# Two transformer layers over 32 graphs on one core: two loads move from SyncE's DMA queue to ScalarE's, and the order tables of five engines are rewritten with them

## The edit

`load_bias` and `load_rows` leave SP's table and become stages of ACT's, issued on ACT's own DMA queue with the same waits. Both are issued while a layer-0 unit is attended, for the graph two units on: the bias behind `exps` of step 0, the rows ahead of `qk_high` of block 1. The five tables are written anew. On SP, quadrant 3 now goes ahead of the store. On PE, ACT, DVE and POOL most steps keep their places around the loop (the tables begin at another step), and some change places with neighbours.

```diff
@@ SP
-                    (stack_quadrant, attend, 3), (load_rows, norm, 0), (load_bias, project, 0),
-                    (move_blocks, attend, 0), (move_blocks, attend, 3), (move_blocks, attend, 2),
-                    (stack_quadrant, project, 0), (stack_quadrant, project, 1), (move_blocks, attend, 1),
-                    (stack_quadrant, project, 2), (store, output, 0),
+                    (stack_quadrant, project, 1), (move_blocks, attend, 1), (stack_quadrant, project, 2),
+                    (stack_quadrant, project, 3), (store, output, 0), (move_blocks, project, 2),
+                    (move_blocks, project, 3), (move_blocks, project, 0), (stack_quadrant, norm, 0),
@@ ACT
+            def load_bias(u, _=0):
+                if u.t >= GRAPHS:
+                    act.wait_ge(neg_done, Unit(max(2 * (u.t - GRAPHS) + 2, 3), UNITS).count(2 * HEADS, 2 * HEADS))
+                act.dma_start(bias[u.t % GRAPHS][:, :, :],
+                               adj[u.t].rearrange("(i p) k -> p i k", p=P)
+                               ).then_inc(bias_loaded[u.t % GRAPHS], 16)
+
+            def load_rows(u, _=0):
+
+                act.wait_ge(stored[u.t % GRAPHS], 16 * (u.t // GRAPHS))
+                act.dma_start(rows_of(u)[:, :, :],
+                               x[u.t].rearrange("(i p) c -> p i c", p=P)
+                               ).then_inc(rows_loaded[u.t % GRAPHS], 16)
...
+                    (load_bias, norm, 0), (exps, attend, 1), (copy_probT, output, 10), (copy_probT, output, 11),
...
+                    (load_rows, norm, 0), (qk_high, project, 1), (copy_probT, attend, 4), (exps, attend, 6),
@@ DVE
+                    (turn_blocks, attend, 0), (turn_blocks, attend, 1), (turn_blocks, attend, 2),
+                    (negate_scores, attend, 4), (turn_blocks, attend, 3), (scale_heads, output, 0),
@@ PE
+                    (transposes, attend, 8), (transposes, attend, 9), (transpose_rows, norm, 0),
+                    (scores, project, 0), (transpose_rows, norm, 1), (transpose_shares, attend, 0),
```

More of the change, by code:

```diff
@@ L356, in slot @@
                 for stage, u, i in (
[L357 to L362, removed]
+                    (add_rest, output, 1), (add_half, output, 8), (add_half, output, 9), (add_half, output, 10),
+                    (invert_deviation, project, 0), (add_half, output, 11), (add_rest, output, 2),
+                    (add_output_bias, attend, 0), (add_half, attend, 0), (add_half, attend, 1),
+                    (add_half, attend, 2), (add_half, attend, 3), (add_rest, attend, 0), (add_half, attend, 4),
+                    (split_heads, output, 0), (add_half, attend, 5), (split_heads, output, 1), (add_half, attend, 6),
+                    (add_half, attend, 7),
                 ):
@@ L457, in slot @@
                 for stage, u, i in (
[L458 to L465, removed]
-                ):
-                    if u is not None and (stage not in (normalise, rows_high) or u.k > 0):
+                    (copy_probT, output, 6), (copy_probT, output, 7), (exps, output, 10), (spread_shares, output, 0),
+                    (exps, output, 11), (normalise, project, 0), (normalise, project, 1), (copy_probT, output, 8),
+                    (rows_high, project, 0), (rows_high, project, 1), (copy_probT, output, 9), (exps, attend, 0),
+                    (load_bias, norm, 0), (exps, attend, 1), (copy_probT, output, 10), (copy_probT, output, 11),
+                    (exps, attend, 2), (copy_sharesT, output, 0), (exps, attend, 3), (spread_shares, output, 1),
+                    (exps, attend, 4), (qk_high, project, 0), (exps, attend, 5), (copy_sharesT, output, 1),
+                    (load_rows, norm, 0), (qk_high, project, 1), (copy_probT, attend, 4), (exps, attend, 6),
+                    (qk_high, project, 2), (exps, attend, 7), (copy_probT, attend, 5), (exps, attend, 8),
+                    (exps, attend, 9),
+                ):
+                    if u is not None and stage in (load_bias, load_rows):
+                        if u.layer == 0 and u.k > 1:
+                            stage(u, i)
+                    elif u is not None and (stage not in (normalise, rows_high) or u.k > 0):
                         stage(u, i)
@@ L619, in slot @@
                     (find_share, attend, 1), (result, output, 1), (statistics, norm, 1), (mean, norm, 0),
+                    (mean, norm, 1), (negate_scores, attend, 11), (add_value_bias, project, 0),
+                    (shift_rows, norm, 0), (add_value_bias, project, 1), (negate_scores, project, 0),
                 ):
```

24 lines of the change are left out of this document (9 added, 15 removed).

## What the kernel has to compute

```python
h = jnp.maximum(_layernorm(x), 0.0)
q, k, v = h @ Wq.T, h @ Wk.T, h @ Wv.T + bv            # 12 heads of 32
scores = q @ k.T * 384 ** -0.5 + bias                   # layer 0: adj + adj, layer 1: adj
p = softmax(where(any(scores != 0), scores, -inf))      # nan_to_num behind it
x = x + (p @ v) @ Wo.T + bo
```

## Baseline

| | |
|---|---|
| time, median of 3 runs (lowest, highest) | 1577.4 us (1576.16, 1578.65) |
| the profiled execution: its own time, its span | 1577.92 us, 1576.1 us |
| PE, PEld busy share | 97%, 90% |
| DVE, ACT, POOL busy share | 87%, 86%, 83% |
| granted TensorE clock | 0.992 of full speed |
| DMA: 260.22 MB, mean rate | 165 GB/s |

### Its profile

The page is one execution under the profiler, slowest core; times in us unless marked ns, Lnnn a source line. Parts: engine busy times, 40 slices in busy tenths (PEclk is TensorE's granted clock), DMA queues, the critical chain, the costliest instruction groups (busy, mean ns, idle before and its releaser), DMA issues.

```text
span 1576.1 us, 45924 instructions
## 1 busy us (share of the span) xinstructions
PE 1524.9 (97%) x13184; PEld 1410.8 (90%) x13184; DVE 1372.9 (87%) x5190; ACT 1361.3 (86%) x4297; POOL 1314.7 (83%) x1673
## 2 busy tenths in 40 slices
PE   5999999999999999999999999999999999999996
PEld 5899899999899989899998998998999998998995
DVE  5899888989898988899888898888899888988984
ACT  5899888889888988898988898888898888888985
POOL 3788788888888888888888888888888888888885
PEclk9999999999999999999999999999999999999998
DMA  8667677777677776777776776777767777767763
GB/s 243 140 155 170 161 173 158 164 174 168 154 173 161 163 172 162 171 163 166 169 171 161 173 160 163 176 160 163 182 153 168 172 166 166 177 153 174 168 137 97
DMA packets 132538, 260.22 MB, mean 165 GB/s; under 512 B 30400, under 2 KB 58560, under 8 KB 132288
## 3 DMA queue, kind: packets, MB, share of 16 engines
q1 hardware_dynamic: 132288, 257.28, 71.3%
HBM read 26.48 MB, written 12.58 MB: 25 GB/s over the span
## 4 chain that ended last, share of the span: by engine, by line
PE 62%; SPq 21%; DMA 8%; issue 3%; DVE 3%; ACT 2%; POOL 0%; ACTq 0%; POOLq 0%; DVEq 0%
PE misc_bank L711 17%; SPq L242 11%; PE misc_bank L758 10%; PE probT_bank L652 10%; SPq L232 9%; PE misc_bank L730 9%; PE score_bank L640 8%; DMA stack<-split_qk 7%; PE values_bank L660 4%; PE values_bank L669 2%; PE misc_bank L691 2%; PE values_bank L746 2%; DVE split_qk L512 1%; ACT split_qk L435 1%; ACT prob L389 1%
## 5 line engine op out<-in xcount | busy, mean ns | idle before, releaser
L389 ACT ACTIVATE prob<-neg,guard 128x256 f32<-128x256 f32 x1536 | 765.4, 510 | 52.8 <-DVE guard L535 52.2
L535 DVE CUSTOM_DVE_ANT_0 neg<-score_bank,bias 128x256 f32<-128x256 f32 x1536 | 570.7, 415 | 55.2 <-PE score_bank L640 50.6
L308 POOL TENSOR_TENSOR half<-neg 128x256 f32<-128x256 f32 x768 | 549.7, 736 | 24.4 <-DVE guard L535 5.7
L640 PE MATMUL score_bank<-stack 96*128 96x256 f32 x1536 | 333.1, 306 | 5.8 <-DMA stack<-split_qk 4.3
L389 ACT ACTIVATION_READ_ACCUMULATOR prob<-neg,guard 128x1 f32 x1536 | 308.3, 201 | 0.0
L401 ACT ACTIVATE probT<-probT_bank 128x512 f32<-128x512 f32 x512 | 295.3, 592 | 5.9 <-PE probT_bank L652 5.9
L652 PE MATMUL probT_bank<-identity,prob 128*128 128x128 f32 x2048 | 290.7, 274 | 1.2 <-ACT probT L401 1.2
L640 PEld LDWEIGHTS score_bank<-stack 96*128 96x128 f32 x1536 | 234.9, 191 | 33.9 <-issue 25.5
L313 POOL TENSOR_TENSOR half<-half 128x512 f32<-128x512 f32 x192 | 246.7, 1285 | 15.1
L652 PEld LDWEIGHTS probT_bank<-identity,prob 128*128 128x128 f32 x2048 | 238.4, 141 | 9.6 <-ACT prob L389 1.4
L435 ACT ACTIVATE split_qk<-misc_bank 128x512 fp32r<-128x512 f32 x192 | 113.4, 591 | 106.5 <-DMA stack<-split_qk 88.8
(11 more groups left out here) (92 smaller groups left out, 3956.3 us busy)
## 6 DMA issues: line engine op xcount, KB each, us to landing
stack<-split_qk SPq DMA_DIRECT2D x768, 192.0 KB, 3.7
moved<-blocks SPq DMA_DIRECT2D x1024, 64.0 KB, 2.0
rows<-x SPq DMA_DIRECT2D x32, 384.0 KB, 4.8
out<-rows SPq DMA_DIRECT2D x32, 384.0 KB, 4.7
bias<-adj SPq DMA_DIRECT2D x32, 256.0 KB, 4.4
neg<-w0q SPq DMA_DIRECT2D x1, 576.0 KB, 4.3
prob<-w0k SPq DMA_DIRECT2D x1, 576.0 KB, 7.2
probT<-w0v SPq DMA_DIRECT2D x1, 576.0 KB, 8.2
```

The source lines that it names most:

```text
L308: nc.gpsimd.tensor_tensor(half[:, step % GROUP, :, :], n[:, :, 0:N // 2], n[:, :, N // 2:N], ALU.add).then_inc(half_done, 1)
L389: nc.scalar.activation(prob[:, step % PROB, q, :], neg[:, step % NEG, q, :], ACT.Exp, scale=-1.0, bias=guard[step // GROUP][:, step % GROU ...
L535: nc.vector.tensor_tensor_reduce(out=neg[:, step % NEG, q, :], in0=score_bank[step % 2][:, q * N:(q + 1) * N], in1=bias[u.t % GRAPHS][:, q ...
L640: mm = nc.tensor.matmul(score_bank[step % 2][:, q * N:(q + 1) * N], stack[:, g, 0, c * N + q * P:c * N + (q + 1) * P], stack[:, g, 1, c * ...
```

## Measured

Change in run time: -1.1%.

The change takes 1559.87 us (median of 4 runs, 1558.13 to 1562.56) where the kernel before takes 1577.54 us (1576.16 to 1578.65) beside it. The ratio is 0.9892, with a 95% interval of 0.9878 to 0.9907. The granted clock is not behind it: its mean was 0.994 to 0.996 in these executions, and in the kernel before 0.992 in the profiled one and, in the median of the executions beside the experiments, 0.994 to 0.995.

A forecast was written before the change was run, and what follows sets the result against it. PE's 27.7 us of waits for `qk_low`, through two loops over SP, were taken as all that could be won. Loop A wins 18.5 us, loop B loses 8.3, net -10.2: 1567 us; forecast 1560 to 1573, 8-in-10 range 1552 to 1587.

The forecast's parts named there:

- the bound: PE's waits for `qk_low` before the queries, 27.7 us, are about all that can be won; PE's matmul time stays unchanged.
- loop A: Loop through SP ending in a layer-1 unit's quadrant 3 and a layer-0 projection; holds the store and 24.0 us of waits.
- The store: On SP, moved behind quadrant 3: makes loop A 1.4 us shorter, 0.59 us of it issue, the remainder transfer.
- The loads leaving SP: On SP, frees 0.7 to 1.0 us per unit, hidden by the wait for turned blocks; taken as 0.
- The bias in loop B: Bias load on ACT, issued as SP issues a layer-0 unit's quadrants 2 and 3: its transfer costs 0.9 us.
- loop B: Loop through SP ending in a layer-0 unit's quadrant 3 and a layer-1 projection; 0.94 us to spare.
- The scores behind half of the row transposes: On PE, scores of step 0 come later by three transposes, making both loops 0.3 us longer.
- The issue on ACT: DMA issue on ACT ahead of `exps` of step 3: 0.6 us, just hidden by the wait of DVE's order.
- the threshold of 1.2 us: Issue time on ACT above about which the slower outcome decides.
- the rival that ended slower: SP and ACT issue by turns, delaying both loops and `exps` of step 3: 1588 us, chance 0.20.
- The rows' load: On ACT ahead of `qk_high` of block 1: 4.8 us to landing, one us before the statistics read it; 0.
- The rival in which both loops fall below PE's time: Bias bytes served late, loop A's gain whole: 1559 us; all waits gone: 1550; put at 1554, chance 0.16.

The follow-up runs named there:

- the change with both mends: The change with the first three scores put back ahead of the row transposes on PE and the bias load behind `qk_high` of block 1: 1547.78 us, ratio 0.9791.
- the scores' order alone: Kernel before with store behind quadrant 3 and loads on ACT, plus the change's PE order of row transposes and first scores: 1561.96 us, ratio 0.9888.
- the four parts of a bias load: The change with each bias load issued on ACT as four DMAs of 32 partitions, same bytes: 1563.10 us, ratio 0.9895.
- the kernel with both: The kernel before with only the store behind quadrant 3 and both loads on ACT at the change's places: 1554.83 us, ratio 0.9848.
- the small DMAs: Kernel before with store behind quadrant 3 and loads on ACT, plus one 2 KB DMA per unit on SP: 1556.56 us, ratio 0.9852.

## Afterwards

### Why the prediction was right, and where its sizes were off

**The two loops** held, the bound did not. PE's waits for `qk_low` fell by 15.9 us, most of the gain; the store decides them and nothing else does as much. In loop A they fell by 18.0 us (24.0 to 6.0), where 18.5 were forecast. But those waits were not all that could be won, as the prediction had it: the change with both mends won 33 us, of which these waits make 22.9 (27.7 to 4.8). So the rest of PE's time did not stay as it was, and no row here says where that difference lies.

**The store**, put at 1.4 us in loop A and, with the scores' 0.3 against it, at 18.5 us. The store alone won 17.5 us, and putting it back in the change lost 18.0: the mechanism and its gain are shown from both sides. The 1.4 itself was too much. The layer-1 distance fell by 1.23 us in the change, and by 1.02 to 1.10 in the three pairs of kernels that differ in the store's place alone; 1.4 had been read from three units. That loop A's gain came out right is partly luck: the scores, put at 0.3 against the store, cost loop A nothing (below), and the two errors of 0.3 us cancel. How the store's cost divides into SP's issue of 0.59 us and its transfer, no run separates.

**The loads leaving SP**, put at 0, was the step that failed: moving them won 6.0 us in the kernel before, 6.5 behind the store's move (0.9889 to 0.9848) and 5.7 in the change. The reason given, that the wait for turned blocks hides the issue, is borne out nonetheless: the issue alone cost 0.6 us, which the ratios can't tell from nothing. It had been read from one unit, though; in the kernel before SP waited for turned blocks in 50 of the 64. The sum left out that a load at the head of SP's queue brings more than its issue, its own wait and its bytes. The Trainium skill (DMA: Bandwidth & Descriptors, Issuing engines are not separate DMA queues) says that issuing on several engines saves only the sequencer's time. Here moving the loads won 6 us, of which the sequencer's time is most likely the smallest part; the move also takes the loads' waits out of SP's queue and gives their bytes another moment, and which of these won it stays open. The measurement decides.

**The bias in loop B**, put at 0.9 us, measured 0.53 to 0.58 against the same kernels with the bias in the quiet stretch. I had scaled the whole cost of the store by its bytes, SP's issue of 0.59 us included, which a load on the other queue doesn't add; and the store's 1.4 was too much to start from. Against the kernel before, where loop B's quadrants were not undisturbed either (8.11 us, where 7.8 are possible), it is only 0.35. This term made the forecast too slow: 8.3 us were to be lost in loop B and the trace shows 2.1 (3.7 to 5.8); 8 to 14 us of waits were named where there are 5.8.

**The scores behind half of the row transposes**, put at 0.3 us in both loops. DVE's wait before them grew from 0.65 to 1.00 us (medians), as forecast. But relative to the unit's first scores the last turn came 0.31 us later in layer-1 units and 0.30 sooner in layer-0 units (medians), so with the first scores' own 0.35 loop B got some 0.65 us of it and loop A nothing; why the two layers differ I didn't find out. With 0.65 for the scores and 0.35 for the bias, loop B stands at 0.65 + 0.35 - 0.94 = 0.06 us, close to its edge, which fits the small loss there. That sum was put together afterwards and is not shown: on the mean the last turn of layer-1 units came only 0.09 us later (8.72 in place of 8.63 us), and with the scores' order alone its median came 0.10 later. The step costs 6.3 to 10.4 us in all (three pairs of kernels, by their ratios), of which 3.8 on a path that the prediction didn't have: PE's own pace, which it took as unchanged.

**The issue on ACT**, put at 0.6 us, is 0.37, and the threshold of 1.2 us was wrong, as far as the bias goes: 2.3 us per bias load did no harm (the rows' load was left as one issue). So the rival that ended slower is out: an issue on ACT doesn't last longer because SP is issuing, and no wait shows in rows of 374 to 417 ns, though each of the 60 overlaps an issue of SP in time. The Trainium skill (Perfetto Trace Analysis, DMA Instruction — HWDGE (DVE, Sync)) says that such a row includes the wait for the lock; none can be seen in these. ACT's own issues in a row do take longer: of the four parts of a bias load the first takes 0.32 us in the median, the others 0.54 to 0.64, and up to 1.94.

**The rows' load**, put at 0, is 4.0 us to landing in the median, and the statistics don't wait for it.

In sum, by ratios: the store's -17.5 and the loads' -6.0 (what the bias takes from the quadrants is in it) add, as the kernel with both shows, and the change won 17.0; so the tables lose some 6.5, the scores' order that or more. The forecast had -18.5, 0, and +8.3 in loop B. So the mechanism of loop A is what was right; that the whole came out within 8 us owes something to luck, as the loads' gain and the tables' loss, both put at nothing or little, are about equal. The rival in which both loops fall below PE's time had 1559 for loop A's gain whole, which is nearer to the time measured than the likeliest 1567; but the bias' bytes, which it took to be served late, did cost 0.53 to 0.58 us, and loop B lost 2.1 us.

### What to carry to other kernels

In one in-order queue ask first what stands ahead of the transfer that somebody waits for: a store that nobody needs soon, placed one step later, was worth more than the new queue. A load moved to another queue takes along its wait and its bytes as well as its issue, so place it where the DMA engines are half idle and behind the step that the loop waits for. And when an order is rewritten, put the pieces back one at a time: here one exchange on PE and one place on ACT hid some 16 us behind a change that looked good by itself.

### What was not expected of the hardware

- A store of 384 KB in SP's queue ahead of quadrant 3 made the way from quadrant 2 to `qk_high` 1.02 to 1.10 us longer, its issue of 0.59 us included; a load of 256 KB issued on ACT's queue at the same moment made it 0.53 to 0.58 us longer. Whether bytes in the same queue cost more than bytes beside it, these runs can't tell, since only the store holds up SP's own issues.
- Behind quadrant 3 an issue on SP took long whatever its size: in the median 0.95 us for 2 KB (the small DMAs), 0.71 and 0.97 for 256 and 384 KB in the kernel before, and 1.02 and 0.96 where only the store was moved. On ACT's queue, with nothing of ACT's just ahead, it took 0.37 us for 256 and 384 KB alike.
- PE takes 0.06 us longer for the same matmuls when the same three scores split the six row transposes and the last eight transposes in two (3.73 against 3.67 us at the shortest, 3.74 against 3.68 in the median, in the change and the kernel before).
